# Router logits as 16 more columns of the first expert's product, on eight Trainium2 cores

## The edit

The normalised similarity matrix, 16 columns, is stored ahead of expert 0's weights in the same buffer, so that expert 0's product has 400 (272) columns, of which 16 are the logits. The gate's own matmuls go. Expert 0 of both tiles of the next block is done before the present block ends, and stays in banks 0 and 1 until the mask is there; the last four experts of a block use banks 2 and 3 alone. All lists of stage 2 are written anew; one for each of TensorE and VectorE is shown.

```diff
+GATE = 2 * E
 ...
-def gate(b):
-    if b == 0:
-        pe.wait_ge(first["gate_dve"], 5)
-    pe.wait_ge(h2_lo.sem, h2_lo.at(b))
-    for i in range(N):
-        cols = slice(i * P, (i + 1) * P)
-        out = lg_bank[:, i * 2 * E:(i + 1) * 2 * E]
-        for hf in range(2):
-            pe.matmul(out, h2T_lo[:, b % 2, hf, cols], t["sn"][:, hf, :], start=(hf == 0), stop=False)
-            last = pe.matmul(out, h2T_hi[:, b % 2, hf, cols], t["sn"][:, hf, :], start=False, stop=(hf == 1))
-    last.then_inc(lg_done.sem, 1)
 ...
+def expert_bank(k):
+    return X[k % 4 if k < CH - 4 else 2 + k % 2]
+
+def bank_before(b, k):
+    if k < N:
+        return b - 1, CH - 4 - 4 + k
+    if k < 4:
+        return b - 1, CH - 4 + k
+    return b, k - (4 if k < CH - 4 else 2)
 ...
 def expert(b, k):
 ...
+    if k < N:
+        pe.wait_ge(h2_lo.sem, h2_lo.at(b))
     if 4 <= k < 4 + N:
         pe.wait_ge(begun.sem, begun.at(b, k - 4 + 1))
     else:
-        pe.wait_ge(combined.sem, combined.at(b, k - 4 - N + 1 if k >= 4 else k - 4 + 1))
+        user, j = bank_before(b, k)
+        pe.wait_ge(combined.sem, combined.at(user, j + 1 - N))
 ...
-    product(pe, X[k % 4][:, 0:w], pairs).then_inc(expert_done.sem, 1)
+    if e == 0:
+        out = X[i][:, 0:GATE + w]
+        for hf in range(2):
+            pe.matmul(out, h2T_hi[:, b % 2, hf, cols], high[:, hf, 0:GATE + w], start=(hf == 0), stop=False)
+            pe.matmul(out[:, GATE:], h2T_hi[:, b % 2, hf, cols], low[:, hf, GATE:GATE + w], start=False, stop=False)
+            last = pe.matmul(out, h2T_lo[:, b % 2, hf, cols], high[:, hf, 0:GATE + w], start=False, stop=(hf == 1))
+        last.then_inc(opened.sem, 1)
+    else:
+        product(pe, expert_bank(k)[:, 0:w], [...]).then_inc(expert_done.sem, 1)
 ...
 def logits(b):
-    dve.wait_ge(lg_done.sem, lg_done.at(b))
-    dve.tensor_reduce(lg[:, :, :], lg_bank.rearrange("p (t s e) -> p t e s", t=N, s=2), AX_X, ALU.add).then_inc(lg_ready.sem, 1)
+    for i in range(N):
+        dve.wait_ge(opened.sem, opened.at(b, i + 1))
+        dve.tensor_reduce(lg[:, i, :], X[i][:, 0:GATE].rearrange("p (s e) -> p e s", s=2), AX_X, ALU.add).then_inc(lg_ready.sem, 1)
 ...
-PE_PLAN = """hidden+2:0 hidden+2:1 expert:0 expert:1 qk_transpose-1 expert:2 expert:3 expert:4 message+2 expert:5
-    h2_transpose+1 expert:6 mlp+2:0 mlp+2:1 expert:7 expert:8 gate+1 expert:9 expert:10 expert:11 expert:12
-    f_transpose+3 expert:13 expert:14 expert:15"""
+PE_PLAN = """hidden+2:0 expert:2 qk_transpose-1 expert:3 hidden+2:1 message+2 expert:4 mlp+2:0 mlp+2:1 expert:5 expert:6
+    h2_transpose+1 expert:7 expert:8 expert:9 expert:10 expert+1:0 expert:11 expert+1:1 expert:12 expert:13
+    f_transpose+3 expert:14 expert:15"""
 ...
-DVE_PLAN = """combine:2 qk_low-1 hidden_low+2:0 hidden_low+2:1 stats+2:0:0 stats+2:0:1 aggr+2:0 den+3:0 combine:3 den+3:1
-    combine:4 den+3:2 combine:5 h2_low+1 stats+2:1:0 combine:6 combine:7 stats+2:1:1 combine:8 aggr+2:1 logits+1
-    combine:9 centre+2:0 centre+2:1 combine:10 add+2:0 combine:11 add+2:1 f_low+3 stats+2:2:0 stats+2:2:1 combine:12
-    router+1:1 aggr+2:2 router+1:2 router+1:3 combine:13 combine:14 router+1:4 combine:15 router+1:5 router+1:6"""
+DVE_PLAN = """qk_low-1 combine:2 hidden_low+2:0 hidden_low+2:1 stats+2:0:0 stats+2:0:1 aggr+2:0 combine:3 den+3:0 den+3:1
+    stats+2:1:0 den+3:2 stats+2:1:1 aggr+2:1 combine:4 combine:5 combine:6 combine:7 h2_low+1 combine:8 combine:9
+    centre+2:0 centre+2:1 add+2:0 combine:10 stats+2:2:0 add+2:1 combine:11 logits+1 stats+2:2:1 combine:12 aggr+2:2
+    router+1:1 combine:13 f_low+3 router+1:2 combine:14 router+1:3 combine:15 router+1:4 router+1:5 router+1:6"""
 ...
-POOL_START: ... add_message+1 ksum_product+3 low_weights+7 residual+2 residual+3 x1_normal+1 scale_features+3 ...
+POOL_START: ... ksum_product+3 rstds+1:1 residual+1 add_message+1 residual+2 low_weights+7 message_norm+2 x1_normal+1 ...
```

More of the change, by code:

```diff
@@ L112, in weight_piece, with by_channel_half, beside_gate, split_place @@
     return slice(n * 2 * W3, (n + 1) * 2 * W3)
+def by_channel_half(a):
+    return a.rearrange("p (h n) -> p h n", h=2)
+def beside_gate(w):
+    return by_channel_half(w[:, 0:2 * (GATE + W3)])
+def split_place(w, n):
+    return beside_gate(w)[:, :, GATE:] if n == 0 else by_channel_half(w[:, 2 * GATE:][:, weight_piece(n)])
 def stage1(nc, t, sems):
@@ L492, in high_weights @@
                 act.wait_ge(raw_in[n], 16)
-                act.activation(t["w_hi"][:, weight_piece(n)], raw(n), ACT.Copy).then_inc(w_high, 1)
+                act.activation(split_place(t["w_hi"], n), by_channel_half(raw(n)), ACT.Copy).then_inc(w_high, 1)
             def fold_copy(n):
@@ L680 @@
-PE_NEXT = """hidden+2:0 expert:0 expert:1 hidden+2:1 expert:2 qk_transpose-1 expert:3 expert:4 expert:5 message+2 expert:6
-    expert:7 h2_transpose+1 expert:8 mlp+2:0 expert:9 mlp+2:1 expert:10 gate+1 expert:11 expert:12 f_transpose+3
-    expert:13 expert:14 expert:15"""
[L683 to L695, removed]
-    router+1:6 combine:15"""
@@ L697 @@
-DVE_PLAN = """combine:2 qk_low-1 hidden_low+2:0 hidden_low+2:1 stats+2:0:0 stats+2:0:1 aggr+2:0 den+3:0 combine:3 den+3:1
-    combine:4 den+3:2 combine:5 h2_low+1 stats+2:1:0 combine:6 combine:7 stats+2:1:1 combine:8 aggr+2:1 logits+1
-    combine:9 centre+2:0 centre+2:1 combine:10 add+2:0 combine:11 add+2:1 f_low+3 stats+2:2:0 stats+2:2:1 combine:12
-    router+1:1 aggr+2:2 router+1:2 router+1:3 combine:13 combine:14 router+1:4 combine:15 router+1:5 router+1:6"""
[L701 to L730, removed]
+PE_START = """hidden:0 hidden:1 message mlp:0 f_transpose+1 mlp:1 hidden+1:0 hidden+1:1 message+1 f_transpose+2 mlp+1:0
+    h2_transpose mlp+1:1 expert:0 expert:1 hidden+2:0 expert:2 expert:3 message+2 expert:4 hidden+2:1 expert:5
+    expert:6 expert:7 mlp+2:0 expert:8 mlp+2:1 expert:9 expert:10 expert:11 f_transpose+3 h2_transpose+1 expert:12
+    expert:13 expert+1:0 expert:14 expert+1:1 expert:15"""
@@ new lines @@
+PE_PLAN = """hidden+2:0 expert:2 qk_transpose-1 expert:3 hidden+2:1 message+2 expert:4 mlp+2:0 mlp+2:1 expert:5 expert:6
+    h2_transpose+1 expert:7 expert:8 expert:9 expert:10 expert+1:0 expert:11 expert+1:1 expert:12 expert:13
+    f_transpose+3 expert:14 expert:15"""
+PE_NEXT = """hidden+2:0 hidden+2:1 expert:2 expert:3 qk_transpose-1 expert:4 expert:5 expert:6 message+2 h2_transpose+1
+    mlp+2:0 mlp+2:1 expert:7 expert:8 expert:9 expert:10 expert+1:0 expert+1:1 expert:11 expert:12 f_transpose+3
+    expert:13 expert:14 expert:15"""
@@ new lines @@
+PE_END = """attend:0 attend:4 attend:1 expert:2 h2_transpose+1 attend:5 expert:3 hidden+2:1 mlp+2:0 attend:6 expert:4
+    expert:5 expert:6 expert:7 expert:8 expert:9 attend:2 hidden+2:0 expert+1:0 expert+1:1 attend:7 expert:10
+    expert:11 attend:8 expert:12 message+2 expert:13 attend:3 qk_transpose-1 expert:14 expert:15 f_transpose+3
+    mlp+2:1"""
+DVE_START = """den+1:0 hidden_low:0 den+1:1 den+1:2 hidden_low:1 stats:0:0 stats:0:1 aggr:0 low_weights+1 centre_message:0
+    centre_message:1 f_low+1 stats:1:0 stats:1:1 den+2:0 aggr:1 den+2:1 centre:0 centre:1 hidden_low+1:0 add:0 add:1
+    den+2:2 stats:2:0 stats:2:1 stats+1:0:0 aggr:2 hidden_low+1:1 low_weights+2 normal_x1 stats+1:0:1 low_weights+3
+    aggr+1:0 h2_low low_weights+4 stats+1:1:0 f_low+2 stats+1:1:1 logits aggr+1:1 router:1 router:2 router:3
+    router:4 router:5 router:6 combine:2 combine:3 hidden_low+2:0 stats+2:0:0 combine:4 centre+1:0 stats+2:0:1
+    add+1:0 centre+1:1 hidden_low+2:1 stats+1:2:0 combine:5 add+1:1 aggr+2:0 stats+1:2:1 combine:6 aggr+1:2
+    low_weights+5 den+3:0 den+3:1 den+3:2 stats+2:1:0 combine:7 combine:8 combine:9 low_weights+6 combine:10
+    combine:11 stats+2:1:1 h2_low+1 aggr+2:1 combine:12 f_low+3 combine:13 centre+2:0 centre+2:1 add+2:0 add+2:1
+    stats+2:2:0 stats+2:2:1 logits+1 aggr+2:2 router+1:1 router+1:2 router+1:3 combine:14 router+1:4 router+1:5
+    router+1:6 combine:15"""
@@ new lines @@
+DVE_PLAN = """qk_low-1 combine:2 hidden_low+2:0 hidden_low+2:1 stats+2:0:0 stats+2:0:1 aggr+2:0 combine:3 den+3:0 den+3:1
+    stats+2:1:0 den+3:2 stats+2:1:1 aggr+2:1 combine:4 combine:5 combine:6 combine:7 h2_low+1 combine:8 combine:9
+    centre+2:0 centre+2:1 add+2:0 combine:10 stats+2:2:0 add+2:1 combine:11 logits+1 stats+2:2:1 combine:12 aggr+2:2
+    router+1:1 combine:13 f_low+3 router+1:2 combine:14 router+1:3 combine:15 router+1:4 router+1:5 router+1:6"""
+DVE_NEXT = """combine:2 qk_low-1 combine:3 hidden_low+2:0 hidden_low+2:1 combine:4 stats+2:0:0 stats+2:0:1 aggr+2:0 combine:5
+    h2_low+1 combine:6 stats+2:1:0 stats+2:1:1 combine:7 den+3:0 den+3:1 combine:8 combine:9 den+3:2 aggr+2:1
+    combine:10 centre+2:0 centre+2:1 logits+1 combine:11 add+2:0 add+2:1 combine:12 stats+2:2:0 stats+2:2:1
+    combine:13 aggr+2:2 f_low+3 router+1:1 combine:14 router+1:2 combine:15 router+1:3 router+1:4 router+1:5
+    router+1:6"""
@@ new lines @@
```

(87 more changed lines are left out.)

## The computation

```python
# x: the tokens after the first block and a layer norm
xn = x / max(norm(x, axis=-1), EPS)
sn = sim_matrix / max(norm(sim_matrix, axis=0), EPS)        # 256 x 8
logits = xn @ sn - sigmoid(gates)
gated = relu(logits); mask = gated > 0
mask = where(no expert active, top two of logits, mask)
routing_weights = softmax(where(mask > 0, gated, -1e9))
q = einsum('tc,ecd,te->td', x, q_proj, mask)                # k, v alike
# causal attention of q, k, v, then o_proj weighted by mask * routing_weights
```

## Where the time went without the edit

| | us |
|---|---|
| median of 3 runs (lowest, highest) | 309.24 (307.18, 309.94) |
| the profiled execution's own time | 309.46 |
| span of its slowest core, core 7 | 307.9 |
| TensorE matmuls busy (share) | 284.9 (93%) |
| VectorE busy (share) | 227.0 (74%) |
| GpSimd busy (share) | 166.8 (54%) |
| ScalarE busy (share) | 122.3 (40%) |

### One profiled run, no edit

One profiled execution on the slowest core, in us unless ns is written; L12 is line 12 of the kernel. 1 busy time (PEld: TensorE's weight loads), 2 busy tenths in 40 slices (PEclk: granted clock), 3 DMA queues, 4 the chain that ended last, 5 costly groups with the idle time before them and its releaser, 6 DMA issues.

```text
span 307.9 us, 7290 instructions; the slowest of 8 cores (303.2 to 307.9 us)
## 1 busy us (share of the span) xinstructions
PE 284.9 (93%) x1970; PEld 269.7 (88%) x1970; DVE 227.0 (74%) x609; ACT 122.3 (40%) x282; POOL 166.8 (54%) x316
## 2 busy tenths in 40 slices
PE   7598789699798999999999999999999988999992
PEld 7598559699797999999999999999999977789771
DVE  1688467959989778786786686678697877877565
ACT  3356756307241415223223213312323367565441
POOL 3165686559987875772872762653302044551073
PEclk9979999869999999999999999999999999999998
DMA  6997951000000000000000000000000000011001
GB/s 145 305 287 76 291 211 66 3 0 2 2 1 2 3 0 0 4 0 2 3 0 0 4 1 2 3 0 0 3 1 2 0 2 2 0 36 35 3 3 65
DMA packets 5702, 12.06 MB, mean 39 GB/s; under 512 B 800, under 2 KB 2976, under 8 KB 5536
## 3 DMA queue, kind: packets, MB, share of 16 engines
q1 hardware_dynamic: 5664, 11.61, 13.7%
HBM read 10.56 MB, written 1.05 MB: 38 GB/s over the span
## 4 chain that ended last, share of the span: by engine, by line
PE 69%; issue 8%; DVE 7%; POOL 7%; ACT 4%; DMA 2%; DVEq 0%; SPq 0%; POOLq 0%; ACTq 0%
PE b_X L105 32%; PE b_F L105 16%; PE c_S L105 7%; PE c_Y L105 3%; PE c_T L1829 3%; DVE x L1796 2%; DMA x<-x_in 2%; POOL b_rstd L972 2%; PE a_kvp L568 1%; DVE a_stats L376 1%; PE b_F L1417 1%; PE c_T L105 1%; PE a_misc L603 1%; POOL x L1705 1%; PE b_F L1431 1%
## 5 line engine op out<-in xcount | busy, mean ns | idle before, releaser
L105 PE MATMUL b_X<-w_lo,b_h2T_hi 128*128 128x384 f32 (+1 forms) x256 | 81.2, 317 | 1.3 <-DVE b_acc L1337 1.3
L105 PE MATMUL b_X<-w_hi,b_h2T_hi 128*128 128x384 f32 (+1 forms) x256 | 79.1, 309 | 0.0
L105 PE MATMUL b_X<-w_hi,b_h2T_lo 128*128 128x384 f32 (+1 forms) x256 | 79.1, 309 | 0.0
L1337 DVE SCALAR_TENSOR_TENSOR b_acc<-b_X,b_mask,b_acc 128x384 f32<-128x384 f32 x112 | 58.7, 541 | 18.5 <-PE b_X L105 15.7
L105 PEld LDWEIGHTS b_X<-w_lo,b_h2T_hi 128*128 128x128 f32 x256 | 48.3, 189 | 1.8 <-issue 1.6
L105 PEld LDWEIGHTS b_X<-w_hi,b_h2T_hi 128*128 128x128 f32 x256 | 48.2, 188 | 0.2
L105 PEld LDWEIGHTS b_X<-w_hi,b_h2T_lo 128*128 128x128 f32 x256 | 48.2, 188 | 0.0
L1705 POOL TENSOR_TENSOR x<-x,c_term 128x256 f32<-128x256 f32 x24 | 17.6, 735 | 24.0 <-ACT c_term L1745 21.8
L970 POOL TENSOR_SCALAR b_ve<-b_mv 128x2 f32<-128x2 f32 x24 | 6.1, 253 | 29.1 <-DVE b_mv L1221 28.4
L1041 POOL TENSOR_TENSOR v_lo<-b_acc,v_hi 128x128 fp32r<-128x128 f32 x16 | 7.4, 461 | 25.2 <-ACT v_hi L1145 25.2
L1113 ACT ACTIVATE b_u<-x,b_negmur,b_rstd 128x256 f32<-128x256 f32 x14 | 7.7, 594 | 31.4 <-POOL b_negmur L1003 31.3
(11 more groups left out here) (294 smaller groups left out, 847.9 us busy)
## 6 DMA issues: line engine op xcount, KB each, us to landing
x<-x_in SPq DMA_DIRECT2D x3, 512.0 KB, 11.2
raw_early<-Wkvq SPq DMA_DIRECT2D x4, 384.0 KB, 21.1
w_raw<-Wkvq SPq DMA_DIRECT2D x4, 384.0 KB, 12.3
w_raw<-xT_in SPq DMA_DIRECT2D x2, 512.0 KB, 10.2
wo_raw<-Wo SPq DMA_DIRECT2D x1, 1024.0 KB, 4.8
out<-x SPq DMA_DIRECT2D x4, 256.0 KB, 2.5
a_xT<-xT_in SPq DMA_DIRECT2D x2, 256.0 KB, 4.6
x<-x_in SPq DMA_DIRECT2D x2, 256.0 KB, 6.9
```

The lines of the kernel that those rows point to most:

```text
L105: last = eng.matmul(out, a, b, start=(begin and i == 0), stop=(end and i == n - 1))
L1337: dve.scalar_tensor_tensor(out=acc[:, b % 2, i, 0:w], in0=X[k % 4][:, 0:w], scalar=mask[:, b % 2, i, e:e + 1], in1=acc[:, b % 2, i, 0:w], ...
```

## Forecast, written ahead of the run

The prediction took TensorE to bound the kernel from 97 to 245 us. Six blocks at 0.73 us net gave 4.4 us, plus a few tenths at most from the start: 304.7 us, range 300.5 to 309.0.

## On the chip

Faster: a run takes 0.86% less time than it did.

The changed kernel takes 307.19 us (median of 18 runs) where the kernel before takes 309.35 us: a ratio of 0.9914, with a 95% interval of 0.9887 to 0.994. The two medians are over all runs, while the ratio leaves out those in which the cores of one die ran at a lower granted clock, and so is not the quotient of the medians. The profiled execution's slowest core, core 4, spans 304.8 us (before core 7, 307.9 us).

A forecast was written before the change was run, and what follows sets the result against it.

The forecast's parts named there:

- The gate holds TensorE for 0.78 us a block: Between expert products in the steady stretch: eight 16-column matmuls, each operand loaded first, hold TensorE 0.78 us a block.
- 0.05 us for the added columns, 0.73 us net a block: Expert 0's products: 16 more columns on eight matmuls at 0.4 ns a column cost 0.05 us; net gain 0.73 us a block.
- Six blocks count, the first two gates are hidden: Gates of blocks 0 and 1 fall before 97 us, where the chain waits on GpSimd; six blocks gain, 4.4 us.
- The two banks are tight, but VectorE has some slack: Last four experts of a block: about 4.5 us of VectorE work against about 4.3 us of other TensorE work.
- The strongest way to the other side: VectorE 1.5 us late at all seven block boundaries, 10 us lost, about 315 us; slower by over 1% given 0.13.
- A few tenths from the start: Start lists take a residual off GpSimd's path ahead of the second block's normalisation; a few tenths of a us at most.
- the sum of 4.4 us: Middle of the kernel: six blocks at 0.73 us net each for the removed gate matmuls, 4.4 us gained.

## Review

### Why the prediction was right, and what it mis-sized

**Main cause.** The kernel is 0.86% faster because eight matmuls a block, the router's gate, left TensorE, which is what the middle of the kernel waits for. Left out of the kernel before, with nothing else changed but the wait that hung on them, they bring it to 304.58 us (ratio 0.9854); put back into the changed kernel, they bring that to 312.97 us (1.0105). In the traces they are worth 4.9 us in the first case and 5.5 us in the second. The new layout as a whole gives 3.3 us of that back. How much of the 3.3 us comes from the last four experts' having two banks in place of four is shown for the last block alone, 0.61 us. About 1.4 us come from a part that the change did not aim at in its words: with the new start TensorE's clock stays up there.

**The forecast itself.** The range, 300.5 to 309.0 us, held 307.19 us. The outcome given most weight, faster by over 1% at 0.60, did not come: 0.86% lies within 1%, which had 0.27. A gain of 4.5 us was forecast, and 2.7 us were measured.

**"The gate holds TensorE for 0.78 us a block": a little low.** The first gate matmul starts at 156.93 us in the kernel before, the later ones come 0.11 us apart, and the next expert product starts at 157.74 us, 0.81 us later; its first matmul then holds TensorE for 0.20 us in place of 0.12 us, which makes 0.89 us. Leaving the gate out shortens a steady block by 0.91 us, putting it back lengthens it by 0.88 us. The 0.78 us were the gap between pieces of the chain, and a piece is drawn up to the end of its last, pipelined matmul, so the gap misses part of the cost. Starts are to be subtracted, not ends.

**"0.05 us for the added columns, 0.73 us net a block": right in the sum.** A steady block went from 23.27 to 22.54 us, 0.73 us. But it is 0.91 us gained and 0.18 us lost: without the gate, the old lists need 22.36 us a block. The added columns explain 0.05 us of the 0.18 us (0.18 against 0.17 us a matmul); the other 0.13 us were not traced.

**"Six blocks count, the first two gates are hidden": right.** Put back, the gates of blocks 2 to 7 cost 0.85 to 0.91 us each and the first two nothing.

**"The two banks are tight, but VectorE has some slack": the layout's cost is the term that was mis-sized.** It was named and left out of the sum, at nothing. At full clock, from the first hidden-layer subtraction to the last combine, the kernel before without its gate takes 190.1 us and the changed kernel 193.4 us: 3.3 us are the price of the new lists, the two banks and the added columns together. In blocks 1 to 4 the slack was enough: VectorE still idles for 9.4 of 45 us in two of them, and TensorE does not wait. In blocks 5 to 7 it was not: there is less work of later blocks to fill in (the last features are transposed before them), and TensorE waits once among the last four experts of each, ahead of the third in blocks 5 and 7 and of the first in block 6. By the starts of the matmuls these waits are 0.4, 0.4 and 0.5 us. The three blocks take 0.24 us longer than before, though two gates left them, worth 0.9 us each, and 2.1 us longer than in the kernel before without its gate (56.1 against 54.0 us). With four banks given back to the last block alone, that block loses its wait and takes 0.61 us less. The other 1.2 us of the 3.3 us lie ahead of block 5, and there TensorE's waits are not the cause: on core 3 they come to 6.0 us in the changed kernel and to 7.5 us in the kernel before without its gate. Apart from the added columns, some 0.05 us a block, the cause of this part stays open.

**The strongest way to the other side** had VectorE 1.5 us late at every block boundary, 10 us lost. In the changed kernel this did not happen in the middle. With the old lists it does, and costs more than the 10 us: the bank rule with them and no gate gives 335.62 us, 31 us above the same kernel with four banks, part of it through the clock, which falls behind the long waits. That the lists were written anew with the rule is what keeps the change on the fast side.

**"A few tenths from the start": too small, and by another mechanism.** From the first hidden-layer subtraction to the first combine the kernel gained 1.38 us. The sums by stretch on core 3, 50 to 62 us, of the kernel before and of the changed one (stretch, length, busy time and instructions of TensorE, its weight loads, VectorE, ScalarE and GpSimd, then the granted clock, DMA share, GB/s), show where:

```profile
50.00:58.00 8.00, 5.38 (x46) 5.17 (x44) 7.17 (x19) 3.82 (x7) 5.08 (x8) 0.98 0.01 3
58.00:62.00 4.00, 3.82 (x21) 3.85 (x22) 2.37 (x7) 0.32 (x1) 3.32 (x7) 0.62 0.00 0
```

```profile
50.00:58.00 8.00, 6.64 (x54) 6.15 (x53) 7.63 (x22) 4.90 (x8) 5.84 (x10) 1.00 0.01 3
58.00:62.00 4.00, 3.42 (x28) 3.25 (x28) 3.04 (x8) 1.64 (x3) 3.32 (x6) 1.00 0.00 0
```

In the kernel before TensorE stands for 2.81 us from 55.4 us on, waiting for VectorE's low half of the hidden layer (`kT_lo`, L1257), and then runs at 1.2 GHz for some 3 us: a 256-column matmul every 0.21 us in place of 0.12 us. All eight cores show such a spell between 57 and 67 us. In the changed kernel the transpose of the features stands ahead of the MLP there, the wait is cut into one of 1.14 us and one of 0.57 us, the granted clock stays at 1.00, and none of the eight cores has a spell there. What such a spell costs is read in the kernel before without its gate, where five cores had it and three had not: 25.6 against 24.1 us to the first combine, 1.5 us. Those three cores had the wait of 2.8 us as well, so the wait makes the spell likely and not certain. Over all traces, it came on 18 of the 24 cores that ran the old start and on none of the 24 that ran the new one. That it is the shorter wait, and nothing else in the new start, that keeps the clock up was not tried by itself.

Part of this comes back on single cores. The changed kernel waits longer for a bank at the end of block 0, 1.6 us where the kernel before waits 1.2 to 1.3 us, and behind that wait the clock fell for 3.4 us on one of its eight cores, the slowest of that execution, and on two of eight in the same kernel with four banks in its last block; in the kernel before it fell on none. There block 1 takes 1.6 us longer. The metric is the slowest core, so such a core can set the time.

So the sum of 4.4 us should have been 4.9 for the gates and 1.7 for the clock, less 3.3 for the layout: 3.3 us on core 3. This splits what was measured and is no check of it by itself; the 2.7 us that the times show have an interval of 1.9 to 3.5 us, which holds it. The predicted 304.7 us was 2.5 us below the measured median, and that it was no farther off is in part luck: the gates and the clock were set too low and the layout's cost was left out, which largely cancelled.

### What to carry to other kernels

A small matmul with an operand of its own is worth removing by the count of its operands, not of its columns: riding along as extra columns of a product whose operand is loaded anyway, it cost a small part of what it cost alone. Price a buffer that the fusion holds on to as carefully as the work that it saves: here leaving two banks to the last four experts cost 31 us, six times what the removed matmuls had freed, as long as the lists were not laid out for it. And try to lay out the lists so that the bound engine's idle time falls into short waits, since a long one can be paid for again in its clock: here about 1.5 us for each time that it fell.

### What the runs showed of the hardware

A matmul of 16 columns came every 0.11 us, one of 256 columns every 0.12 us, one of 384 every 0.17 us, each with a stationary operand of its own. The weight loads of the kernel before, around its gate (start, duration):

```profile
157.04 0.19 PEld L1430 LDWEIGHTS b_F<-sn,b_h2T_lo 128*128 128x128 f32 x1
157.15 0.19 PEld L1431 LDWEIGHTS b_F<-sn,b_h2T_hi 128*128 128x128 f32 x1
```

They too follow each other every 0.11 us, and so do the 128-column transposes of this kernel, eight times as wide. So it is likely that for products this narrow the loads set the pace; no run changed the loads alone. The Trainium skill, page "TensorE: Matmul & The Clock Gate", section "LDWEIGHTS (loading the stationary operand)", gives the time of a load in ns as its columns over 1.2, which makes an estimate of 107 ns for 128 columns. The distance of the loads in the trace, 0.11 us, agrees with it, though each load is drawn 0.19 us long.

The first matmul after the 16-column ones held TensorE longer than its like: after the gate of the kernel before, the first 256-column product from 157.74 to 157.94 us, 0.20 us in place of 0.12 us. Why was not tried.

The granted clock fell to half (1.2 GHz) behind single waits of TensorE, and not each time. Behind a wait of 2.8 us early in stage 2 it fell on 18 of 24 cores, behind one of 2.1 us at the end of block 0 (the kernel before without its gate) on 4 of 8, behind one of 1.6 us at the same place (the changed kernel, and the one with four banks in its last block) on 3 of 16, and behind one of 1.2 to 1.3 us there (the kernel before) on none of 8.
